# Cross-attention on 8 cores: Q in one run, the mask product in front of V, V begun with key chunk 0 alone

## The chip, the cores and the metric

One Trainium2 chip, all 8 of its cores. Each core takes one of the 8 batch entries and works alone; nothing is exchanged. The metric is the device time of the slowest core in microseconds (us), as the median over runs.

## The reference

Per batch entry: 112 text rows `x`, 375 audio rows (the "keys"), 512 features, 16 heads of 32. Everything is fp32.

```python
a = layer_norm(audio_kv) * gamma + beta          # 375 x 512
Q = x @ Wq.T;  K = a @ Wk.T;  V = a @ Wv.T       # split into 16 heads of 32
scores = einsum('bhtd,bhsd->bhts', Q, K) * 32**-0.5, masked by keys
out = einsum('bhts,bhsd->bhtd', softmax(scores), V) @ Wo.T
return x + tanh(gate) * out
```

## The kernel before

The kernel is written by hand for each engine: five instruction lists (PE = TensorE, ACT = ScalarE, DVE = VectorE, POOL = GpSimd, SP = the queue that issues the loads), tied by semaphores. An engine works its list strictly in the order in which it is written, so an instruction that waits holds everything behind it on its engine.

The 375 keys lie in three chunks of 128, 128 and 119 rows (`c` = 0, 1, 2; the first two are the "early" keys, the last the "late" ones), the 512 features in four blocks of 128 (`k` = 0..3). To get fp32 accuracy at the speed of one pass, each operand of the K and V products is split into a rounded high part and the rest as low part (`zt_hi`/`zt_lo`, `wv_hi`/`wv_lo`, `wk_hi`/`wk_lo`), and three products high·high, high·low, low·high are summed in PSUM (`part3`, L197 to L199; `project_early_v`, L227).

The way of a key chunk: its statistics on DVE (L513, L517, L521), the power -0.5 of the variance on POOL (`rstd`, L657), normalising on DVE (`normalise_z`, L526, chunk 1 in two halves) or, for chunk 2, on ACT (L419), then four transposes on PE (`transpose_z`, L218) into one PSUM bank for each block k, where gamma is multiplied in while ACT rounds the high part (`high_z`, L438) and DVE takes the low part (`low_z`, L537). Before the change both parts of a block are made for the two early chunks at once, 256 columns wide. The high part of Wv is rounded on ACT (`high_wv`, L443), its low part on DVE (`low_wv`, L546); for Wk that is POOL (`high_wk`, L669) and DVE (`low_wk`, L542).

PE's list: 58 matmuls on zeros (`keep_busy`, L357), transposes of chunks 0 and 1, six more matmuls on zeros (`FILL`), V of the early keys, then Q (L255), the mask product (L204, spreads the key mask to 112 rows), transposes of chunk 2 and K of quads 0 and 1 mixed with one another, the scores of quad 0 (L297), and from there K, scores, late V, transposes of the probabilities (L315), the product with V (L339) and the output projection in turn. That tail is not touched by the change. DVE's list begins as

```python
normalise_z(0, slice(0, D)); normalise_z(1, slice(0, HALF)); normalise_z(1, slice(HALF, D))
low_wv(0); low_z(0, False); low_wv(1); low_z(1, False); key_stats(2) ...
low_wv(3); low_z(3, False); low_wk(0)
for k in range(KB): low_z(k, True)          # late keys
low_wk(1); low_wk(2); low_wk(3)
```

The functions that the change touches, and what calls them:

Of the kernel before, what the change touches and what calls it, by code (L numbers as in the profile page):

```python
# [5 lines left out]
F32 = mybir.dt.float32  # L6
# [13 lines left out]
WARM_UP = 58  # L20
FILL = 6
WARM_COLS = 128
DMA = 16


def build(nc, x, xT, ctx_in, mask, wqT, wkT, wvT, woT, small, out):
# [18 lines left out]
    with ExitStack() as stack:  # L45
# [3 lines left out]
        def sem(name):  # L49
            return stack.enter_context(nc.semaphore(name))  # L50
# [46 lines left out]
        WARM_BANK = 2  # L97
        MASK_BANK = 2
        Q_BANK = 3
# [19 lines left out]
        bh_ready, bl_ready = sem("bh_ready"), sem("bl_ready")  # L119

        q_done, z_done, k_done, v_done = sem("q_done"), sem("z_done"), sem("k_done"), sem("v_done")
        s_done, t_done, o_done, y_done = sem("s_done"), sem("t_done"), sem("o_done"), sem("y_done")
# [17 lines left out]
        PT_BY_ACT = ((0, 0), (1, 0), (1, 2), (2, 1), (3, 0), (3, 2))  # L140
        PT_BY_DVE = tuple((q, c) for q in range(Q) for c in range(C) if (q, c) not in PT_BY_ACT)

        def wait_pt(eng, q, c):
# [8 lines left out]
        def _(sp):  # L152
# [29 lines left out]
            load_block(wq, wqT, 1, wq_loaded)  # L182
            load_block(wq, wqT, 2, wq_loaded)
            load_block(wk, wkT, 1, wk_loaded)
            load_block(wq, wqT, 3, wq_loaded)
            load_block(wk, wkT, 2, wk_loaded)
            load_block(wk, wkT, 3, wk_loaded)
            load_half_wo(0)
# [6 lines left out]
        def _(pe):  # L195
# [10 lines left out]
            def transpose_z(c):  # L206
                if c == 0:
                    pe.wait_ge(z_dve, 1)
                elif c == C - 1:
                    pe.wait_ge(z_act, 1)  # L210
                for k in range(KB):
                    if c == 1:

                        pe.wait_ge(z_dve, 2 + k // (KB // 2))
                    elif c == C - 1:

                        pe.wait_ge(zl_ready[k], 1)
                    mm = nc.tensor.transpose(banks[:, Z_BANKS[k], 128 * c:128 * c + KEYS[c]],  # L218
                                             z[0:KEYS[c], c, 128 * k:128 * (k + 1)], ident[0:KEYS[c], 0:KEYS[c]])
                    if c > 0:  # L220
                        mm.then_inc(z_done, 1)

            def project_early_v(k):

                def part(lhs, rhs, first, last):
                    for c in range(C - 1):
                        mm = nc.tensor.matmul(banks[:, V_BANKS[c], :], lhs[:, k, 128 * c:128 * (c + 1)], rhs[:, k, :],  # L227
                                              start=first, stop=last)
# [5 lines left out]
                part(zt_hi, wv_hi, k == 0, False)  # L234
                pe.wait_ge(wvl_dve, k + 1)
                part(zt_hi, wv_lo, False, False)
                pe.wait_ge(zl_ready[k], 1)
                part(zt_lo, wv_hi, False, k == KB - 1)

# [9 lines left out]
            def project_q(k):  # L249

                if k == 0:
                    pe.wait_ge(xt_loaded, DMA)
                pe.wait_ge(wq_loaded[k], DMA)
                for q in range(Q):
                    mm = nc.tensor.matmul(banks[:, Q_BANK, T * q:T * (q + 1)], wq[:, k, 128 * q:128 * (q + 1)], xt[:, k, :],  # L255
                                          start=(k == 0 and q == 0), stop=(k == KB - 1), skip_group_check=True)
                if k == KB - 1:
                    mm.then_inc(q_done, 1)

            def project_k(q, k):  # L260
                if q == 0:
                    if k == 0:
                        pe.wait_ge(bh_ready, 1)
                        pe.wait_ge(bl_ready, 1)
                    pe.wait_ge(zl_ready[k], 2)
                    pe.wait_ge(wkl_dve, k + 1)
                if k == 0:
                    if q < KB - 1:

                        pe.wait_ge(zl_ready[q], 2)  # L270
                    else:

                        pe.wait_ge(k_ready, 1)
# [6 lines left out]
            def scores(q):  # L280

                pe.wait_ge(k_ready, q + 1)
                for g in range(PER_QUAD):
                    h = PER_QUAD * q + g
                    earlier = [m for m in range(h) if S_BANKS[m] == S_BANKS[h]]
                    if h == 0:
                        pe.wait_ge(q_ready, 1)

                        pe.wait_ge(mask_ready, 1)
                        pe.wait_ge(v_ready, C - 1)  # L290
                        pe.wait_ge(zl_ready[KB - 1], 2)
                    if earlier:
# [75 lines left out]
            spread_mask()  # L368
            transpose_z(2)
            project_q(1)  # L370
            project_k(0, 0)
            project_k(1, 0)
            project_q(2)
            project_k(0, 1)
            project_k(1, 1)
            project_q(3)
            project_k(0, 2)
            project_k(0, 3)
            project_k(1, 2)
            project_k(1, 3)  # L380
            scores(0)
# [25 lines left out]
        def _(act):  # L407
# [22 lines left out]
            def copy_q():  # L430
                act.wait_ge(q_done, 1)
                nc.scalar.activation(q_sb[:, :, :], banks[:, Q_BANK, 0:Q * T], ACT.Copy).then_inc(q_ready, 1)

            def high_z(k, late):
                keys = slice(EARLY, S) if late else slice(0, EARLY)
# [54 lines left out]
            copy_v(1)  # L490
            copy_mask()
            copy_q()
# [17 lines left out]
        def _(dve):  # L510
# [18 lines left out]
            def low_beta():  # L529
                dve.wait_ge(bh_ready, 1)  # L530
                nc.vector.tensor_tensor(zt_lo[:, :, S:SE], small_sb[:, KB:2 * KB].unsqueeze(2), zt_hi[:, :, S:SE].bitcast(F32),
                                        ALU.subtract).then_inc(bl_ready, 1)

            def low_z(k, late):
                keys = slice(EARLY, S) if late else slice(0, EARLY)
                dve.wait_ge(zh_ready[k], late + 1)
                nc.vector.scalar_tensor_tensor(zt_lo[:, k, keys], banks[:, Z_BANKS[k], keys], small_sb[:, k:k + 1],  # L537
                                               zt_hi[:, k, keys].bitcast(F32), ALU.mult, ALU.subtract).then_inc(zl_ready[k], 1)
# [207 lines left out]
```

## Time and profile before

| | before |
|---|---|
| median of 3 runs | 50.16 us (50.06 to 50.35) |
| the profiled execution's own time | 50.08 us |
| its span on the slowest core (core 5) | 48.3 us |
| spans of all cores | 47.3 to 48.3 us |
| busy on core 5: PE, DVE, ACT, POOL | 43.5 (90%), 32.1 (67%), 24.4 (51%), 11.4 (24%) us |
| TensorE clock granted | 1.00 on seven cores, 0.993 on core 4 |

The span runs from the first to the last instruction of a core; 1.8 us of the execution's time lie around it. Times in a profile are counted from the start of a core's span. A core whose span is longer than the others' sets the metric, so each step below has to be read on several cores.

### The profile page before, as it was taken

The numbers are of one execution on the slowest core, as the hardware profiler recorded it, in microseconds if no ns is written. First come the engines' busy times: TensorE is split into PE (matmuls) and PEld (weight loads), VectorE is DVE, ScalarE is ACT, GpSimd is POOL, SyncE is SP. The second block draws the span as 40 slices with busy tenths as digits, with TensorE's granted clock in tenths as the row PEclk, the third lists the DMA queues.
The fourth block names the chain that finished last, engine by engine and source line by source line (L and its number), as shares of the span: only waits on it lengthen the run. The fifth ranks groups of instructions, "written<-read, shape, count | busy, mean of one in ns | idle before, by whom it ended". The sixth has DMA issues, their size and how long they took to land.

```text
span 48.2 us, 1072 instructions; the slowest of 8 cores (47.3 to 48.3 us)
## 1 busy us (share of the span) xinstructions
PE 43.5 (90%) x397; PEld 36.9 (77%) x397; DVE 32.1 (67%) x89; ACT 24.4 (51%) x65; POOL 11.4 (24%) x25
## 2 busy tenths in 40 slices
PE   2999947999999999999999999999999999999600
PEld 2999935878889799999578496555889999999400
DVE  0002996879955095952999999999998782771600
ACT  0550505996006397013009959599999966540000
POOL 4300163000283429793600002205020200000000
PEclk9999999999999999999999999999999999999999
DMA  0199989999998999930000000000000000000041
GB/s 0 31 246 297 207 236 292 303 310 326 318 206 247 360 321 350 335 114 19 0 0 0 7 0 7 14 0 0 0 0 0 0 0 0 14 0 0 0 131 60
DMA packets 3381, 5.72 MB, mean 119 GB/s; under 512 B 489, under 2 KB 841, under 8 KB 3376
## 3 DMA queue, kind: packets, MB, share of 16 engines
q1 hardware_dynamic: 3102, 5.54, 39.5%
q10 hardware_dynamic: 274, 0.12, 1.0%
q8 instruction: 3, 0.05, 0.4%
q14 instruction: 2, 0.02, 0.1%
HBM read 5.43 MB, written 0.23 MB: 117 GB/s over the span
## 4 chain that ended last, share of the span: by engine, by line
PE 77%; DMA 8%; DVE 6%; POOL 2%; issue 1%
PE banks L197 12%; PE banks L227 12%; PE banks L315 10%; PE banks L199 10%; PE banks L198 10%; DMA z<-ctx_in 8%; PE banks L255 7%; PE banks L297 7%; PE banks L339 5%; PE banks L218 3%; DVE stats L513 3%; POOL rstd L657 2%; DVE rows L592 1%; DVE z L526 1%; DVE mv L517 1%; PE banks L324 1%
## 5 line engine op out<-in xcount | busy, mean ns | idle before, releaser
L451 ACT ACTIVATE probs<-probs,nbias 112x375 f32<-112x375 f32 x16 | 9.5, 597 | 4.3 <-DVE nbias L564 4.3
L564 DVE CUSTOM_DVE_ANT_0 probs<-banks,mask_bias 112x375 f32<-112x375 f32 x16 | 7.8, 537 | 0.0
L357 PE MATMUL banks<-zeros 128*128 128x128 bf16 x64 | 6.2, 284 | 0.9 <-POOL zeros L681 0.9
L357 PEld LDWEIGHTS banks<-zeros 128*128 128x128 bf16 x64 | 5.9, 135 | 0.9 <-POOL zeros L681 0.9
L197 PE MATMUL banks<-zt_hi,wk_hi 128*128 128x376 f32 x16 | 5.8, 361 | 0.0
L199 PE MATMUL banks<-zt_hi,wk_lo 128*128 128x376 f32 x16 | 5.4, 335 | 0.0
L198 PE MATMUL banks<-zt_lo,wk_hi 128*128 128x376 f32 x16 | 5.3, 333 | 0.0
L513 DVE BATCH_NORM_STATS2 stats<-z 128x6 f32<-128x512 f32 (+1 forms) x3 | 2.1, 687 | 4.6 <-DMA z<-ctx_in 4.6
L315 PE MATMUL banks<-ident,probs 112*128 112x112 f32 (+1 forms) x48 | 5.1, 261 | 0.0
L315 PEld LDWEIGHTS banks<-ident,probs 112*128 112x128 f32 (+1 forms) x48 | 4.7, 140 | 0.4 <-issue 0.2
L678 POOL COPY row_inv<-inverse 112x128 f32<-112x128 f32 x4 | 1.9, 484 | 12.2 <-DVE inverse L570 12.2
L657 POOL TENSOR_TENSOR rstd<-var_eps,minus_half 128x1 f32<-128x1 f32 (+1 forms) x3 | 2.3, 783 | 9.8 <-DVE var_eps L521 9.8
L542 DVE TENSOR_TENSOR wk_lo<-wk,wk_hi 128x512 fp32r<-128x512 f32 x4 | 3.5, 888 | 1.6 <-POOL wk_hi L669 1.6
L255 PE MATMUL banks<-xt,wq 128*128 128x112 f32 x32 | 4.2, 273 | 0.0
L255 PEld LDWEIGHTS banks<-xt,wq 128*128 128x128 f32 x32 | 4.1, 191 | 0.1
L575 DVE COPY probs_t<-banks 128x448 f32<-128x448 f32 (+1 forms) x6 | 3.7, 624 | 0.7 <-PE banks L315 0.4
L438 ACT ACTIVATE zt_hi<-banks,small_sb 128x256 fp32r<-128x256 f32 (+1 forms) x8 | 2.9, 418 | 1.9 <-PE banks L218 1.9
L197 PEld LDWEIGHTS banks<-zt_hi,wk_hi 128*128 128x128 f32 x16 | 3.0, 188 | 1.1 <-issue 1.1
L537 DVE SCALAR_TENSOR_TENSOR zt_lo<-banks,small_sb,zt_hi 128x256 fp32r<-128x256 f32 (+1 forms) x8 | 3.0, 407 | 1.3 <-ACT zt_hi L438 1.2
L297 PE MATMUL banks<-k_sb,q_sb 32*112 32x375 f32 x32 | 3.6, 519 | 0.0
L669 POOL TENSOR_SCALAR wk_hi<-wk 128x512 fp32r<-128x512 f32 x4 | 3.0, 756 | 2.3 <-DMA wk<-wkT 2.3
L443 ACT ACTIVATE wv_hi<-wv 128x512 fp32r<-128x512 f32 x4 | 2.5, 636 | 1.8 <-DMA wv<-wvT 1.8
(64 smaller groups left out, 80.6 us busy)
## 6 DMA issues: line engine op xcount, KB each, us to landing
wv<-wvT SPq DMA_DIRECT2D x4, 256.0 KB, 5.9
wk<-wkT SPq DMA_DIRECT2D x4, 256.0 KB, 9.1
wq<-wqT SPq DMA_DIRECT2D x4, 256.0 KB, 7.8
wo<-woT SPq DMA_DIRECT2D x2, 512.0 KB, 10.9
z<-ctx_in SPq DMA_DIRECT2D x2, 256.0 KB, 3.9
z<-ctx_in SPq DMA_DIRECT2D x1, 224.0 KB
xt<-xT SPq DMA_DIRECT2D x1, 224.0 KB, 7.7
rows<-x SPq DMA_DIRECT2D x1, 224.0 KB, 11.7
```

Source lines behind the costliest of these rows:

```text
L197: nc.tensor.matmul(dst, lhs[0], rhs[0], start=first, stop=False)
L198: nc.tensor.matmul(dst, lhs[0], rhs[1], start=False, stop=False)
L199: return nc.tensor.matmul(dst, lhs[1], rhs[0], start=False, stop=last)
L227: mm = nc.tensor.matmul(banks[:, V_BANKS[c], :], lhs[:, k, 128 * c:128 * (c + 1)], rhs[:, k, :], start=first, stop=last)
L255: mm = nc.tensor.matmul(banks[:, Q_BANK, T * q:T * (q + 1)], wq[:, k, 128 * q:128 * (q + 1)], xt[:, k, :], start=(k == 0 and q == 0), stop ...
L297: mm = nc.tensor.matmul(banks[0:T, S_BANKS[h], 0:S], q_sb[lanes, q, :], k_sb[lanes, q, :], start=True, stop=True)
L315: mm = nc.tensor.transpose(banks[0:WIDE[c], PT_BANKS[n], T * g:T * (g + 1)], probs[:, h, 128 * c:128 * c + WIDE[c]], ident[0:T, 0:T])
L357: nc.tensor.matmul(banks[:, WARM_BANK, 0:WARM_COLS], zeros[:, 0:128], zeros[:, :], start=True, stop=True)
L451: nc.scalar.activation(probs[:, h, 0:S], probs[:, h, 0:S], ACT.Exp, bias=nbias[:, h:h + 1], scale=-1.0, accum_out=probs[:, h, S:SE]).then_ ...
L513: nc.vector.bn_stats(stats[0:KEYS[c], c, :], z[0:KEYS[c], c, :]).then_inc(stats_ready, 1)
L564: nc.vector.tensor_tensor_reduce(probs[:, h, 0:S], banks[0:T, S_BANKS[h], 0:S], mask_bias[:, :], -SCALE, -SCALE * LEAST_MAX, ALU.add, ALU. ...
L575: nc.vector.tensor_copy(probs_t[0:WIDE[c], q, c, :], banks[0:WIDE[c], PT_BANKS[n], 0:PER_QUAD * T]).then_inc(pt_dve, 1)
```

## The change

Four things. (1) The PE list drops the six `FILL` matmuls, puts the mask product behind the transposes of chunk 0, and projects block 0 of V for chunk 0 alone before the transposes of chunk 1, then for chunk 1. (2) Block 0 of the keys is rounded chunk by chunk: `high_first_z` and `low_first_z`, 128 columns wide, twice each, in place of one 256 wide. (3) The lists of ACT and DVE follow: `high_wv(1)` moves ahead of chunk 1's rounding, `copy_mask` ahead of `high_z(2)`, and on DVE `low_wv(0)` moves ahead of both halves of `normalise_z(1)`. (4) Q is projected in one run (only the transposes of chunk 2 stand between its first and second block), K of quads 0 and 1 follows whole, and the loads come in that order: xt, Wq 0 to 3, Wk 0 to 3, where Wk 0 stood ahead of xt and Wk 1 ahead of Wq 3.

```diff
 # SP
-            load_block(wk, wkT, 0, wk_loaded)
             sp.dma_start(xt[:, :, :], xT).then_inc(xt_loaded, DMA)
-            load_block(wq, wqT, 0, wq_loaded)
...
+            for k in range(KB):
+                load_block(wq, wqT, k, wq_loaded)
+            for k in range(KB):
+                load_block(wk, wkT, k, wk_loaded)
 # PE
+            def project_first_v(c):
+                def part(lhs, rhs, first):
+                    nc.tensor.matmul(banks[:, V_BANKS[c], :], lhs[:, 0, 128 * c:128 * (c + 1)], rhs[:, 0, :], start=first, stop=False)
+                pe.wait_ge(zh_ready[0], c + 1)
+                pe.wait_ge(wvh_act, 1)
+                part(zt_hi, wv_hi, True)
+                pe.wait_ge(wvl_dve, 1)
+                part(zt_hi, wv_lo, False)
+                pe.wait_ge(zl_ready[0], c + 1)
+                part(zt_lo, wv_hi, False)
...
             transpose_z(0)
+            spread_mask()
+            project_first_v(0)
             transpose_z(1)
-            keep_busy(FILL)
-            for k in range(KB):
+            project_first_v(1)
+            for k in range(1, KB):
                 project_early_v(k)
 # ACT
             high_wv(0)
-            high_z(0, False)
+            high_first_z(0)
+            high_wv(1)
+            high_first_z(1)
             high_z(1, False)
-            high_wv(1)
+            copy_mask()
             high_z(2, False)
...
 # DVE
+            def low_first_z(c):
+                keys = slice(128 * c, 128 * (c + 1))
+                dve.wait_ge(zh_ready[0], c + 1)
+                nc.vector.scalar_tensor_tensor(zt_lo[:, 0, keys], banks[:, Z_BANKS[0], keys], small_sb[:, 0:1],
+                                               zt_hi[:, 0, keys].bitcast(F32), ALU.mult, ALU.subtract).then_inc(zl_ready[0], 1)
...
             normalise_z(0, slice(0, D))
+            low_wv(0)
             normalise_z(1, slice(0, HALF))
+            low_first_z(0)
             normalise_z(1, slice(HALF, D))
-            low_wv(0)
-            low_z(0, False)
+            low_first_z(1)
             low_wv(1)
             low_z(1, False)
```

In the transposes of chunk 1, block 0 now also waits for `low_first_z(0)` (`zl_ready[0]`), because both touch one PSUM bank.

VectorE's list at the start of V, with what each instruction waits for in brackets (`wvh_act` counts the blocks of `wv_hi` that ACT has rounded, `rstd_ready` the chunks whose `rstd` POOL has made, `zh_ready0` the roundings of block 0). Before:

```order
L526 TENSOR_SCALAR z<-z,mv,rstd 128x512 [waits rstd_ready]
L526 TENSOR_SCALAR z<-z,mv,rstd 128x256 [waits rstd_ready] x2
L546 TENSOR_TENSOR wv_lo<-wv,wv_hi 128x512 [waits wvh_act]
L537 SCALAR_TENSOR_TENSOR zt_lo<-banks,small_sb,zt_hi 128x256 [waits zh_ready0]
L546 TENSOR_TENSOR wv_lo<-wv,wv_hi 128x512 [waits wvh_act]
L537 SCALAR_TENSOR_TENSOR zt_lo<-banks,small_sb,zt_hi 128x256 [waits zh_ready1]
```

After, the same stretch:

```order
L547 TENSOR_SCALAR z<-z,mv,rstd 128x512 [waits rstd_ready]
L573 TENSOR_TENSOR wv_lo<-wv,wv_hi 128x512 [waits wvh_act]
L547 TENSOR_SCALAR z<-z,mv,rstd 128x256 [waits rstd_ready]
L558 SCALAR_TENSOR_TENSOR zt_lo<-banks,small_sb,zt_hi 128x128 [waits zh_ready0]
L547 TENSOR_SCALAR z<-z,mv,rstd 128x256 [waits rstd_ready]
L558 SCALAR_TENSOR_TENSOR zt_lo<-banks,small_sb,zt_hi 128x128 [waits zh_ready0]
L573 TENSOR_TENSOR wv_lo<-wv,wv_hi 128x512 [waits wvh_act]
```

The low part of Wv's block 0, which waits for ACT's rounding of it, now stands ahead of both halves of chunk 1's normalising.

TensorE's list from the first transposes to the second block of V. Before:

```order
L218 MATMUL banks<-ident,z 128x128 x8
L357 MATMUL banks<-zeros 128x128 x6
L227 MATMUL banks<-wv_hi,zt_hi 128x512 x2
L227 MATMUL banks<-wv_lo,zt_hi 128x512 x2
L227 MATMUL banks<-wv_hi,zt_lo 128x512 x2
```

After:

```order
L217 MATMUL banks<-ident,z 128x128 x4
L203 MATMUL banks<-mask_row,ones 112x375
L227 MATMUL banks<-wv_hi,zt_hi 128x512
L227 MATMUL banks<-wv_lo,zt_hi 128x512
L227 MATMUL banks<-wv_hi,zt_lo 128x512
L217 MATMUL banks<-ident,z 128x128 x4
L227 MATMUL banks<-wv_hi,zt_hi 128x512
L227 MATMUL banks<-wv_lo,zt_hi 128x512
L227 MATMUL banks<-wv_hi,zt_lo 128x512
```

The transposes of chunk 1 now stand behind the three products of chunk 0, and so behind everything that those wait for.

SyncE's loads of Wk, xt and Wq. Before:

```order
L154 DMA wk<-wkT 128x512
L180 DMA xt<-xT 128x448
L154 DMA wq<-wqT 128x512 x3
L154 DMA wk<-wkT 128x512
L154 DMA wq<-wqT 128x512
L154 DMA wk<-wkT 128x512 x2
```

After:

```order
L182 DMA xt<-xT 128x448
L157 DMA wq<-wqT 128x512 x4
L157 DMA wk<-wkT 128x512 x4
```

Wk 0 moves from the first of these nine places to the sixth, Wk 1 from the sixth to the seventh; Wk 2 and Wk 3 keep theirs.

## Rows read from the trace of the kernel before

**Rows 1.** Spans and mean granted TensorE clock of the cores

```profile
core 2: 48.0 us, clock 1.000
core 3: 47.7 us, clock 1.000
...
core 5: 48.3 us, clock 1.000
```

**Rows 2.** Chain that ended last, core 5, in time order: start, us, what

```profile
9.00 0.34 PE banks L357 x6
9.33 5.74 PE banks L227 x24
15.07 0.88 PE banks L255 x8
15.95 0.29 PE banks L204
16.24 0.56 PE banks L218 x4
```

**Rows 3.** Timeline of TensorE, core 2: start, us, engine, instructions [idle before]

```profile
7.11 1.53 PE L218 MATMUL banks<-ident,z 128*128 128x128 f32 x8 [0.88 <-DVE z L526]
...
8.84 0.73 PE L227 MATMUL banks<-wv_hi,zt_hi 128*128 128x512 f32 x2
...
10.34 0.63 PE L227 MATMUL banks<-wv_hi,zt_hi 128*128 128x512 f32 x2
...
14.53 1.04 PE L255 MATMUL banks<-xt,wq 128*128 128x112 f32 x8
...
15.79 0.63 PE L218 MATMUL banks<-ident,z 119*128 119x119 f32 x4
```

**Rows 4.** Timeline of TensorE, core 2, K of quad 1's last blocks to the scores

```profile
22.14 0.33 PE L197 MATMUL banks<-zt_hi,wk_hi 128*128 128x376 f32 x1
...
22.66 0.33 PE L197 MATMUL banks<-zt_hi,wk_hi 128*128 128x376 f32 x1
...
23.27 0.90 PE L297 MATMUL banks<-k_sb,q_sb 32*112 32x375 f32 x8
```

**Rows 5.** Timeline of ScalarE, core 2

```profile
7.63 0.63 ACT L443 ACTIVATE wv_hi<-wv 128x512 fp32r<-128x512 f32 x1 [2.42 <-DMA wv<-wvT]
8.31 0.84 ACT L438 ACTIVATE zt_hi<-banks,small_sb 128x256 fp32r<-128x256 f32 x2
...
16.21 1.11 ACT L438 ACTIVATE zt_hi<-banks,small_sb 128x119 fp32r<-128x119 f32 x4 [1.26 <-PE banks L218]
```

**Rows 6.** Timeline of VectorE, core 2

```profile
7.41 0.73 DVE L526 TENSOR_SCALAR z<-z,mv,rstd 128x256 f32<-128x256 f32 x2 [0.45 <-POOL rstd L657]
8.29 0.69 DVE L546 TENSOR_TENSOR wv_lo<-wv,wv_hi 128x512 fp32r<-128x512 f32 x1 [0.15 <-ACT wv_hi L443]
...
16.61 1.09 DVE L537 SCALAR_TENSOR_TENSOR zt_lo<-banks,small_sb,zt_hi 128x119 fp32r<-128x119 f32 x4 [1.19 <-ACT zt_hi L438]
```

**Rows 7.** Timeline of GpSimd, core 2

```profile
6.51 0.86 POOL L657 TENSOR_TENSOR rstd<-var_eps,minus_half 128x1 f32<-128x1 f32 x1 [0.37 <-DVE var_eps L521]
...
16.70 0.62 POOL L669 TENSOR_SCALAR wk_hi<-wk 128x512 fp32r<-128x512 f32 x1 [2.01 <-DMA wk<-wkT]
17.98 1.42 POOL L669 TENSOR_SCALAR wk_hi<-wk 128x512 fp32r<-128x512 f32 x2 [0.66 <-DMA wk<-wkT]
```

**Rows 8.** Timeline of ScalarE, core 5

```profile
6.51 0.63 ACT L443 ACTIVATE wv_hi<-wv 128x512 fp32r<-128x512 f32 x1 [0.93 <-DMA wv<-wvT]
```

**Rows 9.** Timeline of VectorE, core 5

```profile
6.79 0.54 DVE L526 TENSOR_SCALAR z<-z,mv,rstd 128x512 f32<-128x512 f32 x1
7.77 0.73 DVE L526 TENSOR_SCALAR z<-z,mv,rstd 128x256 f32<-128x256 f32 x2 [0.44 <-POOL rstd L657]
```

**Rows 10.** Timeline of ScalarE, core 3

```profile
7.59 0.63 ACT L443 ACTIVATE wv_hi<-wv 128x512 fp32r<-128x512 f32 x1 [3.25 <-DMA wv<-wvT]
```

**Rows 11.** Timeline of TensorE, core 3, where V begins

```profile
8.64 0.73 PE L227 MATMUL banks<-wv_hi,zt_hi 128*128 128x512 f32 x2 [0.55 <-ACT zt_hi L438]
```

More of the change, by code:

```diff
@@ L20 @@
 WARM_UP = 58
-FILL = 6
 WARM_COLS = 128
@@ L97, in build @@
         WARM_BANK = 2
-        MASK_BANK = 2
+        MASK_BANK = 3
         Q_BANK = 3
@@ L119, in build @@
         bh_ready, bl_ready = sem("bh_ready"), sem("bl_ready")
+        first_z_done = sem("first_z_done")
         q_done, z_done, k_done, v_done = sem("q_done"), sem("z_done"), sem("k_done"), sem("v_done")
@@ L141, in build, with early_parts @@
         PT_BY_DVE = tuple((q, c) for q in range(Q) for c in range(C) if (q, c) not in PT_BY_ACT)
+        def early_parts(k):
+            return C - 1 if k == 0 else 1
         def wait_pt(eng, q, c):
@@ L214, in transpose_z @@
                         pe.wait_ge(z_dve, 2 + k // (KB // 2))
-                    elif c == C - 1:
-                        pe.wait_ge(zl_ready[k], 1)
+                    if c == C - 1 or c == 1 and k == 0:
+                        pe.wait_ge(zl_ready[k], c if k == 0 else 1)
                     mm = nc.tensor.transpose(banks[:, Z_BANKS[k], 128 * c:128 * c + KEYS[c]],
@@ L221, in transpose_z, with part @@
                         mm.then_inc(z_done, 1)
+                    elif k == 0:
+                        mm.then_inc(first_z_done, 1)
+            def project_first_v(c):
[8 more added lines that the diff above has]
+                part(zt_lo, wv_hi, False)
             def project_early_v(k):
-                def part(lhs, rhs, first, last):
+                def part(lhs, rhs, last):
                     for c in range(C - 1):
                         mm = nc.tensor.matmul(banks[:, V_BANKS[c], :], lhs[:, k, 128 * c:128 * (c + 1)], rhs[:, k, :],
-                                              start=first, stop=last)
+                                              start=False, stop=last)
                         if last:
@@ L233, in project_early_v @@
                 pe.wait_ge(wvh_act, k + 1)
-                part(zt_hi, wv_hi, k == 0, False)
+                part(zt_hi, wv_hi, False)
                 pe.wait_ge(wvl_dve, k + 1)
-                part(zt_hi, wv_lo, False, False)
+                part(zt_hi, wv_lo, False)
                 pe.wait_ge(zl_ready[k], 1)
-                part(zt_lo, wv_hi, False, k == KB - 1)
+                part(zt_lo, wv_hi, k == KB - 1)
             def project_late_v(k):
@@ L251, in project_q @@
                 if k == 0:
+                    pe.wait_ge(mask_ready, 1)
                     pe.wait_ge(xt_loaded, DMA)
@@ L264, in project_k @@
                         pe.wait_ge(bl_ready, 1)
-                    pe.wait_ge(zl_ready[k], 2)
+                    pe.wait_ge(zl_ready[k], early_parts(k) + 1)
                     pe.wait_ge(wkl_dve, k + 1)
@@ L268, in project_k @@
                     if q < KB - 1:
-                        pe.wait_ge(zl_ready[q], 2)
+                        pe.wait_ge(zl_ready[q], early_parts(q) + 1)
                     else:
@@ L287, in scores @@
                         pe.wait_ge(q_ready, 1)
-                        pe.wait_ge(mask_ready, 1)
                         pe.wait_ge(v_ready, C - 1)
-                        pe.wait_ge(zl_ready[KB - 1], 2)
+                        pe.wait_ge(zl_ready[KB - 1], early_parts(KB - 1) + 1)
                     if earlier:
@@ L362, in _ @@
             transpose_z(0)
+            spread_mask()
+            project_first_v(0)
             transpose_z(1)
-            keep_busy(FILL)
-            for k in range(KB):
+            project_first_v(1)
+            for k in range(1, KB):
                 project_early_v(k)
             project_q(0)
-            spread_mask()
             transpose_z(2)
[L370 to L380, printed above, removed]
+            for k in range(1, KB):
+                project_q(k)
+            for q in range(2):
+                for k in range(KB):
+                    project_k(q, k)
             scores(0)
@@ L432, in copy_q, with high_first_z @@
                 nc.scalar.activation(q_sb[:, :, :], banks[:, Q_BANK, 0:Q * T], ACT.Copy).then_inc(q_ready, 1)
+            def high_first_z(c):
+                keys = slice(128 * c, 128 * (c + 1))
+                act.wait_ge(small_loaded, DMA)
+                if c == 0:
+                    act.wait_ge(first_z_done, 1)
+                else:
+                    act.wait_ge(z_done, 1)
+                nc.scalar.activation(zt_hi[:, 0, keys], banks[:, Z_BANKS[0], keys], ACT.Identity,
+                                     scale=small_sb[:, 0:1]).then_inc(zh_ready[0], 1)
             def high_z(k, late):
@@ L532, in low_beta @@
                                         ALU.subtract).then_inc(bl_ready, 1)
+            def low_first_z(c):
+                keys = slice(128 * c, 128 * (c + 1))
+                dve.wait_ge(zh_ready[0], c + 1)
+                nc.vector.scalar_tensor_tensor(zt_lo[:, 0, keys], banks[:, Z_BANKS[0], keys], small_sb[:, 0:1],
+                                               zt_hi[:, 0, keys].bitcast(F32), ALU.mult, ALU.subtract).then_inc(zl_ready[0], 1)
             def low_z(k, late):
                 keys = slice(EARLY, S) if late else slice(0, EARLY)
-                dve.wait_ge(zh_ready[k], late + 1)
+                dve.wait_ge(zh_ready[k], early_parts(k) + late)
                 nc.vector.scalar_tensor_tensor(zt_lo[:, k, keys], banks[:, Z_BANKS[k], keys], small_sb[:, k:k + 1],
```

7 lines of the change are left out of this document (removed).

## The prediction

> **What bounds the kernel now.** I read the cores' spans first, because the metric is the slowest of eight: core 5 has 48.3 us, core 2 48.0, core 3 47.7, all at a granted clock of 1.00 [rows 1]. Then the chain that ended last. From the transposes of chunk 1 on it is TensorE alone, one instruction behind the other: the six fills 0.34, the 24 V products 5.74, a block of Q 0.88, the mask product 0.29, the transposes of chunk 2 0.56 [rows 2]. So every piece taken from TensorE's list is won, unless the piece behind it then waits for something. Third come the timelines of the other engines around the start of V, on more than one core. On core 5 Wv's block 0 is rounded early (from 6.51) [rows 8], before the keys are ready; on core 2 ScalarE sat idle until that block landed and rounded it from 7.63 to 8.26 [rows 5], on core 3 from 7.59 to 8.22 [rows 10]. V could begin at 8.84 and 8.64 there [rows 3, 11]. On core 2 the normalising of chunk 1 (7.41) was long done by then, and VectorE took up the low part of Wv's block 0 only at 8.29, after 0.15 of waiting for the rounding [rows 6]. That difference between the cores decides this change.
>
> **What is removed.** The fills, 0.34 in the chain [rows 2]: they stood between the transposes and the first V product, which waits for `zh_ready[0]` anyway, so they are worth less than that; I give them no term of their own and work out when V comes instead. The mask product, 0.29 [rows 2], leaves the stretch behind V; its new place is in the idle time before chunk 0 is rounded, so 0.29 is a real gain. Copying the mask moves in ScalarE's list to between two roundings that V needs later; ScalarE has room there: a block of V takes 1.50 on TensorE (8.84 to 10.34 [rows 3]), a block's roundings 0.63 and 0.42 [rows 5], and the copy is narrower than the 0.63 one, so nothing; without that room it would cost up to 0.63 once. `high_wv(1)` moves into ScalarE's idle time before chunk 1. xt and Wq come one load sooner and Q asks for them no sooner than now: nothing. The run of Q and then of K does the same 16 and 24 products as before with fewer changes between the two kinds; K's next pair starts 0.52 behind the last (22.14 to 22.66), and the step into another kind shows 0.61 (22.66 to 23.27) [rows 4], so a change costs about 0.1, and with four such changes turned into one I take 0.1 as gain (bounds 0 and 0.3).
>
> **What the new VectorE order does, core 2.** `low_wv(0)` keeps its time, 8.29 to 8.98, since it waits for the rounding of a block that lands no sooner. But both halves of chunk 1's normalising now stand behind it. Two halves take 0.73, so one is 0.41 and the next begins 0.32 after it; four narrow low parts of 119 columns take 1.09, so one is 0.34 at a pitch of 0.25 [rows 6]. First half 8.90 to 9.31, `low_first_z(0)` 9.22 to 9.56, second half 9.47 to 9.88. TensorE: the transposes of chunk 0 start at 7.11 [rows 3], the mask follows, ScalarE rounds chunk 0 behind Wv (8.17 to 8.48; four narrow ones take 1.11, one 0.31 [rows 5]), so V's very first product runs at 8.5, which is 0.3 sooner than before. The second waits for `wv_lo` until 9.03, the third for `low_first_z(0)` until 9.6, and chunk 1's transposes stand behind it: 9.9. Before, they were over when V began at 8.84. The first needs 0.33 to arrive, ScalarE rounds 10.27 to 10.58, the three products of chunk 1 run from 10.63 at 0.233 each (18 products from 10.34 to 14.53 [rows 3]) and 0.1 for the restart: block 1 of V begins at 11.4 where it began at 10.34 [rows 3]. **Loss 1.06.** The idle pieces that make it up: before the third product 0.35, the turn transposes, rounding, product 0.45, and the second one 0.27; the rest of VectorE keeps up (`low_wv(1)` then ends at about 11.6, wanted at 11.9).
>
> From there V, Q 0 and the late transposes run at their old pace: transposes of chunk 2 at 15.79 [rows 3] + 1.06 - 0.29 = 16.56. From there to the scores it was 23.27 - 15.79 = 7.48 [rows 3, 4]; less 0.1 that is 7.38, so scores at 23.94. **Core 2: +1.06 - 0.29 - 0.10 = +0.67, span 48.0 + 0.67 = 48.7.** Core 3: rounding ends 0.04 sooner, so block 1 of V at 11.36 against 8.64 + 1.50 = 10.14 [rows 10, 11]: +1.22 - 0.39 = +0.83, span 48.5. The other cores lie between this kind and the next.
>
> **Core 5**, where the block is early: rounding ends 7.14 [rows 8], chunk 0 is normalised 6.79 to 7.33 [rows 9], so `low_wv(0)` runs 7.25 to 7.94 without waiting, chunk 1's first half at 7.85 (was 7.77 [rows 9]), chunk 0's rounding 7.84 to 8.15, products 8.25 to 9.0, transposes 9.0, rounding 9.37 to 9.68, products from 9.73, block 1 of V at 10.5 against 9.20 + 1.50 = 10.7. The unknown here is `rstd` of chunk 1: it took 0.86 on GpSimd while chunk 0 was being normalised [rows 7], and the low part of Wv now follows that at once. If GpSimd goes first, VectorE loses up to 0.4. Bounds -0.2 and +0.2; with -0.39 from the rest the span is 47.7 to 48.1. The cores change places and core 2 is the slowest.
>
> **The K stretch.** `low_wk(0)` stands ahead of the four late low parts in VectorE's list, and Wk 0 now lands in the slot of the old Wk 1, which was rounded from 16.70 [rows 7]. So on core 2: rounding 16.70 to 17.32, `low_wk(0)` 17.36 to 18.05, late low parts 17.96 to 19.0 (they began at 16.61 [rows 6]), then `low_wk(1)` to `(3)` at a pitch of 0.60: 18.96, 19.56, 20.16 to 20.85. K of quad 0 comes in one go now, so its block 3 is asked for at 16.56 + 0.47 + 3 x 0.88 + 3 x 0.52 + 0.1 = 21.3. That holds by 0.45. Two roundings in a row took 1.42 where one takes 0.62 [rows 7], so they stretch each other; bounds 0 and 0.5 more on VectorE: end at 20.9 to 21.4. In the sum it costs 0 (bound 0.1), since V is already late. If V were not late, it would be the next limit: scores not before 20.9 + 5 x 0.52 + 0.1 = 23.6, up to 24.1, against 23.27.
>
> On the two engines the trace shows `rstd` at 0.86 and pairs of roundings at 1.42 [rows 7]. The Trainium skill, GPSIMD Engine Reference, Key points, says that GpSimd shares its SBUF interfaces with VectorE and contends with instructions that have two SBUF inputs or run in a two-port mode. `low_wv` and `low_wk` are of the first kind. By that rule the upper bounds above hold and core 2 comes to 48.8; by the rows' plain durations it is 48.7. The trace agrees with the rule in kind.
>
> **Sum.** Slowest core 48.3 before, 48.7 after: +0.4. The profiled execution had 50.08, so 50.5 by its own measure; the median lay 0.08 above it, which gives 50.6. A measurement of this kernel tells about 0.5% (0.25 us) from no change.
>
> **Rivals.**
> 1. *The K stretch alone binds* (V's delay smaller than I say, because Wv 0 lands earlier in most executions). For it: core 5's 6.51 [rows 8]. Against: two cores above at 7.6 [rows 5, 10]. Core 2's scores at 23.6 to 24.1 give +0.3 to +0.8 there, spans 48.3 to 48.8: 50.1 to 50.6. Chance 0.15.
> 2. *Faster: the start works as its list says.* On every slow core Wv 0 is there before chunk 0 is normalised; then all behave as core 5, and the mask's 0.29, the fewer changes and up to 0.2 at the start stay: spans at 47.7 to 48.1, time 49.5 to 49.9. It decides if the rounding of Wv 0 ends before about 7.3 on the cores that now have 7.6 to 7.63 as its start, and if Wk's low parts keep up. Chance 0.12.
> 3. *Gains and losses cancel*: slowest core at 48.1 to 48.4, since the core with the late keys is not the one with the late block; time 49.9 to 50.3. Chance 0.08.
> 4. *The clock falls*, because TensorE idles in several short pieces where it ran on. Against: 0.88 and 0.55 of idle left the clock at 1.00 on cores 2 and 3 [rows 1, 3, 11]. If the V products ran at 1.2 instead of 2.4 GHz, each would take twice 0.233; a third of the 18 gives +1.4, so 52. Chance 0.03.
>
> **How the numbers follow.** Forecast 50.6, own range 50.3 to 51.1 (upper end: core 2 with GpSimd's full price and the slowest of several nearly equal cores), chance 0.62. Slower by over 0.5%: 0.62 less 0.03, half of rival 1, rival 4, rounded to 0.72. Within: half of rival 1, most of rival 3: 0.16. Faster: 0.12. The range 50.1 to 51.1 leaves out rivals 2 and 4 and a little of 3.
>
> **What would show it.** Right: VectorE waits in front of `low_wv(0)` with chunk 1's halves behind it; on cores with a late Wv 0 three idle pieces on TensorE between the first V product and block 1, which begins at about 11.4; the mask product hidden; Q and K blocks at 0.88 and 0.52 as before. Wrong: block 1 of V at or before 10.4 on the slow cores; a wait inside K that is longer than 0.3; or a tail behind the scores that is not the old 24.7 (48.0 - 23.27) long.

## The result, and the profile after

The changed kernel takes **50.45 us** (median of 19, 50.13 to 52.12) against 50.14 (median of 19, 49.80 to 50.45) for the kernel before on the same chip: a ratio of 1.0059, interval 1.0035 to 1.0083, so 0.3 us slower. Ratios leave out executions in which one die ran at a lower clock; where those are so many that no ratio is left, I compare the mean span of the cores whose granted clock stayed at 0.999 or above.

The spans of the cores after, to be read beside [rows 1]:

```profile
core 1: 48.6 us, clock 0.991
core 2: 47.7 us, clock 1.000
core 3: 48.5 us, clock 1.000
core 4: 48.7 us, clock 1.000
core 5: 47.8 us, clock 1.000
...
core 7: 48.4 us, clock 1.000
```

Cores 2 and 5, the two slowest of the three in [rows 1], are now among the fastest (of the others, core 6 had 48.2 before and core 0 48.1). So the loss must be looked for on the cores that are slow now, and the cores must be sorted by what happened on them, not by their number. The first kind is core 4. Its chain that ended last, from where Wv's block 0 landed to the end of V (start, length, what):

```profile
7.68 0.64 ACT wv_hi L463
8.35 0.69 DVE wv_lo L573
9.04 0.33 DVE z L547
9.36 0.27 DVE zt_lo L558
9.68 0.50 PE banks L227
10.39 0.38 ACT zt_hi L451
10.80 0.97 PE banks L227 x3
11.78 4.19 PE banks L241 x18
```

In [rows 2], on a core where the block was early, this stretch belonged to TensorE alone. Now the chain walks over ScalarE and VectorE: rounding, low part, first half of chunk 1, low part of chunk 0. The timeline of TensorE on the same core answers to [rows 3]:

```profile
6.64 0.61 PE L217 MATMUL banks<-ident,z 128*128 128x128 f32 x4
7.18 0.36 PE L203 MATMUL banks<-mask_row,ones 1*112 1x375 bf16 x1
8.62 0.50 PE L227 MATMUL banks<-wv_hi,zt_hi 128*128 128x512 f32 x1 [1.08 <-ACT zt_hi L451]
9.09 0.49 PE L227 MATMUL banks<-wv_lo,zt_hi 128*128 128x512 f32 x1
9.68 0.50 PE L227 MATMUL banks<-wv_hi,zt_lo 128*128 128x512 f32 x1
10.02 0.60 PE L217 MATMUL banks<-ident,z 128*128 128x128 f32 x4
10.80 0.50 PE L227 MATMUL banks<-wv_hi,zt_hi 128*128 128x512 f32 x1 [0.19 <-ACT zt_hi L451]
...
11.61 0.63 PE L241 MATMUL banks<-wv_hi,zt_hi 128*128 128x512 f32 x2
...
23.98 0.90 PE L312 MATMUL banks<-k_sb,q_sb 32*112 32x375 f32 x8
```

The rounding ended at 8.31 and block 1 of V starts at 11.61, 3.30 later. The pieces forecast for a late block are there: a pause before the second product and another before the third, the transposes of chunk 1, a pause of 0.19, the second chunk's turn. The mask product lies in idle time and costs nothing. Core 5 is the kind where the block was early (rounding ended 7.18):

```profile
7.42 0.63 PE L217 MATMUL banks<-ident,z 128*128 128x128 f32 x4 [0.94 <-DVE z L547]
...
8.27 0.50 PE L227 MATMUL banks<-wv_hi,zt_hi 128*128 128x512 f32 x1
...
10.66 0.63 PE L241 MATMUL banks<-wv_hi,zt_hi 128*128 128x512 f32 x2
```

Its block 1 starts 3.24 after the transposes of chunk 0. Before, core 2 took the same 3.23 (7.11 to 10.34 [rows 3]). Starting with one chunk gains nothing even there: what is won by the early first product is handed back in the turn product, transposes, rounding, product.

Over the eight cores of this profile two sums give the start of block 1 to within 0.05: transposes of chunk 0 + 3.25, or end of the rounding of Wv 0 + 3.3, whichever is later. What follows is shorter than it was: from block 1 to the transposes of chunk 2 TensorE takes 5.07 on core 4 (11.61 to 16.68), where core 2 before took 5.45 (10.34 to 15.79 [rows 3]), and from there to the scores 7.30 (to 23.98), where it took 7.48.

The second kind of slow core had V early and lost its time later. Core 3, TensorE, K of quad 0:

```profile
18.68 0.42 PE L196 MATMUL banks<-zt_hi,wk_hi 128*128 128x376 f32 x1
...
19.55 0.41 PE L196 MATMUL banks<-zt_hi,wk_hi 128*128 128x376 f32 x1
...
20.57 0.41 PE L196 MATMUL banks<-zt_hi,wk_hi 128*128 128x376 f32 x1 [0.26 <-DVE wk_lo L569]
...
21.17 0.41 PE L196 MATMUL banks<-zt_hi,wk_hi 128*128 128x376 f32 x1
...
23.90 0.90 PE L312 MATMUL banks<-k_sb,q_sb 32*112 32x375 f32 x8
```

The blocks start 0.87, 1.02 and 0.60 apart, where the undisturbed pitch is 0.52. From K's first product to the scores that makes 5.22 where core 4 needs 4.28 (19.70 to 23.98): 0.94 lost. The bracket shows only 0.26 of it, because ends of matmuls are modelled; the differences of the starts are the safe reading. VectorE and GpSimd on core 3 at that time:

```profile
17.12 0.69 DVE L569 TENSOR_TENSOR wk_lo<-wk,wk_hi 128x512 fp32r<-128x512 f32 x1 [3.15 <-POOL wk_hi L697]
17.73 1.08 DVE L564 SCALAR_TENSOR_TENSOR zt_lo<-banks,small_sb,zt_hi 128x119 fp32r<-128x119 f32 x4
18.72 2.30 DVE L569 TENSOR_TENSOR wk_lo<-wk,wk_hi 128x512 fp32r<-128x512 f32 x3
```

```profile
16.46 3.42 POOL L697 TENSOR_SCALAR wk_hi<-wk 128x512 fp32r<-128x512 f32 x4 [2.03 <-DMA wk<-wkT]
```

Three low parts took 2.30, where the pitch of 0.60 that I had taken gives 1.88 (twice 0.60 and one of 0.68), and K asks for one every 0.52. But the pitch is not what sets core 3 apart. Core 2 began K at the same 18.68, its three low parts took the same 2.30, and its scores came 4.28 later. GpSimd, VectorE and TensorE on core 2:

```profile
15.44 0.62 POOL L697 TENSOR_SCALAR wk_hi<-wk 128x512 fp32r<-128x512 f32 x1 [1.01 <-DMA wk<-wkT]
```

```profile
17.70 2.30 DVE L569 TENSOR_TENSOR wk_lo<-wk,wk_hi 128x512 fp32r<-128x512 f32 x3
```

```profile
20.65 0.33 PE L198 MATMUL banks<-zt_hi,wk_lo 128*128 128x376 f32 x1
...
22.96 0.90 PE L312 MATMUL banks<-k_sb,q_sb 32*112 32x375 f32 x8
```

Wk 0 landed a microsecond later on core 3 (rounding from 16.46, not 15.44), and everything on VectorE behind it moved with it. Core 7 lost still more, 1.38: it began K earliest (18.08), and GpSimd, and with it VectorE, waited for the transfers of Wk's later blocks too.

```profile
19.16 1.69 DVE L569 TENSOR_TENSOR wk_lo<-wk,wk_hi 128x512 fp32r<-128x512 f32 x2 [0.51 <-POOL wk_hi L697]
```

```profile
18.46 1.25 POOL L697 TENSOR_SCALAR wk_hi<-wk 128x512 fp32r<-128x512 f32 x2 [0.93 <-DMA wk<-wkT]
```

Again two sums hold, on all eight cores to within 0.02: the scores start at K's first product + 4.28, or at the end of the last low part of Wk + 2.87, whichever is later. On core 3 the second gives 21.02 + 2.87 = 23.89, on core 7 20.85 + 2.87 = 23.72 (measured 23.74). On the cores at a clock of 1.00 of the later profiles with K in a run they hold to within 0.03.

The kernel before needed a new block of Wk far less often. TensorE before, core 3, the first product of blocks 0, 1 and 2 of K (each block serves both quads, and a block of Q stands between):

```profile
16.95 0.41 PE L197 MATMUL banks<-zt_hi,wk_hi 128*128 128x376 f32 x1
...
18.87 0.42 PE L197 MATMUL banks<-zt_hi,wk_hi 128*128 128x376 f32 x1
...
20.79 0.42 PE L197 MATMUL banks<-zt_hi,wk_hi 128*128 128x376 f32 x1
```

One every 1.92; only block 3 came 0.60 behind block 2. The last low part of Wk was ready at about the same time in both kernels (20.1 to 21.2 over the eight cores before, 20.0 to 21.0 after). What moved is the demand: on core 2 the first product with it stood at 21.98 before,

```profile
21.98 0.33 PE L199 MATMUL banks<-zt_hi,wk_lo 128*128 128x376 f32 x1
```

and stands at 20.65 now (above). From the scores on, every core takes 24.7 as before.

### The profile page after: what moved, and what is told of

Read it like the earlier page. It is cut to its first block, busy times and chain, and to the rows that moved or that the text cites. A ratio compares the mean times of both kernels' runs of the same rounds, so it can differ in the third digit from the quotient of the medians.

```text
span 48.7 us, 1065 instructions; the slowest of 8 cores (47.7 to 48.7 us)
## 1 busy us (share of the span) xinstructions
PE 43.6 (90%) x391; PEld 36.6 (75%) x391; DVE 31.4 (64%) x90; ACT 24.7 (51%) x66; POOL 11.2 (23%) x25
## 4 chain that ended last, share of the span: by engine, by line
PE 73%; DMA 12%; DVE 4%; ACT 2%; SPq 2%; issue 1%; ACTq 0%
DMA wv<-wvT 12%; PE banks L196 12%; PE banks L330 10%; PE banks L197 10%; PE banks L198 9%; PE banks L241 9%; PE banks L271 7%; PE banks L312 7%; PE banks L354 5%; PE banks L227 3%; SPq L164 2%; DVE wv_lo L573 1%; ACT wv_hi L463 1%; PE banks L217 1%; DVE rows L619 1%
## 5 line engine op out<-in xcount | busy, mean ns | idle before, releaser
L573 DVE TENSOR_TENSOR wv_lo<-wv,wv_hi 128x512 fp32r<-128x512 f32 x4 | 2.7, 682 | 2.2 <-ACT wv_hi L463 2.2
L569 DVE TENSOR_TENSOR wk_lo<-wk,wk_hi 128x512 fp32r<-128x512 f32 x4 | 3.0, 787 | 1.6 <-POOL wk_hi L697 1.6
L582 DVE TENSOR_SCALAR k_sb<-banks 128x375 f32<-128x375 f32 x4 | 2.4, 611 | 2.1 <-PE banks L198 2.1
L477 ACT ACTIVATE probs_t<-banks 128x448 f32<-128x448 f32 (+1 forms) x6 | 3.1, 542 | 0.4 <-PE banks L330 0.4
```

Of the source, the lines that this page charges most:

```text
L573: nc.vector.tensor_tensor(wv_lo[:, k, :], wv[:, k, :], wv_hi[:, k, :].bitcast(F32), ALU.subtract).then_inc(wvl_dve, 1)
```

## The experiments

The theory after the result: there are two losses, V's start on cores with a late Wv 0 and the K run on the others, and since the metric is the slowest core, either alone would show. The rivals: V's start alone is the loss, or VectorE's order in it; or the K run alone.

### The order on VectorE

```diff
             normalise_z(0, slice(0, D))
-            low_wv(0)
             normalise_z(1, slice(0, HALF))
-            low_first_z(0)
             normalise_z(1, slice(HALF, D))
+            low_wv(0)
+            low_first_z(0)
             low_first_z(1)
```

> The changed kernel with one thing undone: on VectorE both halves of chunk 1's normalising stand again ahead of the low part of Wv's block 0. My theory now (two losses of about equal size: the start of V serialised behind Wv's block 0 on cores where that block lands late, and the K stretch waiting for the low parts of Wk on others): on a late core the third product of chunk 0 comes 0.3 us sooner, on an early core the second one waits for the low part of Wv and block 1 of V begins 0.4 to 0.6 later, K-bound cores stay; so the time stays within 0.2 us of the changed kernel, ratio to the kernel before 1.002 to 1.009. Rival (the VectorE order alone carries the loss of 1.06 on late cores, as my prediction put it): the slowest core comes down to 48.1 to 48.3, ratio 0.996 to 1.001.

Measured: median 51.80 (50.63 to 52.18), with the granted clock at 0.81 for part of every execution, so no ratio. That begins only after 20 us; up to there the trace can be read. Core 4, where the rounding ended at 7.90:

```profile
8.21 0.50 PE L227 MATMUL banks<-wv_hi,zt_hi 128*128 128x512 f32 x1 [0.57 <-ACT zt_hi L451]
...
10.88 0.40 PE L241 MATMUL banks<-wv_hi,zt_hi 128*128 128x512 f32 x1
```

Block 1 comes 2.98 after the rounding instead of 3.30. So VectorE's order carries 0.3 of the delay on a core with a late block (core 4 is the only such core of this profile). On cores with an early one this order is worse: block 1 comes 3.89 behind the transposes of chunk 0 instead of 3.25 (core 1: 7.03 and 10.92), since the low part of Wv 0 now stands behind both halves of chunk 1's normalising, and these wait for its `rstd`. The rest of the delay isn't the order on VectorE. It goes away with the chunk-by-chunk start as a whole (1.94 instead of 2.98, next section); that chunk 1's transposes stand behind chunk 0's products on TensorE is how the trace reads, and no run moves these transposes alone. The forecast for this run as a time can't be judged, because of the clock.

### One part undone at a time

V's old start, the rest as changed, run on two chips. Both chunks go together and the fills are back; the wide rounding of block 0 and the old places of `high_wv(1)` and `low_wv(0)` come back with them and are not shown:

```diff
             transpose_z(0)
             spread_mask()
-            project_first_v(0)
             transpose_z(1)
-            project_first_v(1)
-            for k in range(1, KB):
+            keep_busy(FILL)
+            for k in range(KB):
                 project_early_v(k)
```

> The start of V and the roundings of block 0 as before the change (wide, chunk 1 transposed before any V product); the hidden mask product, the run of Q, the order of K and of the loads stay changed. Mine: V comes at its old time or earlier, Q and K are asked for sooner, and K's blocks 2 and 3 now wait for the low parts of Wk on many cores, so most of the 0.39 us is not seen: ratio 0.996 to 1.004, with gaps of 0.3 to 1.0 us between K products of quad 0 on some cores. Rival (the start of V is the only loss): 0.990 to 0.994, no gaps.

> The changed order of Q, K and loads with the old start of V, a second time. Mine: gaps of 0.3 to 1.0 us in K of quad 0 eat what the hidden mask gives: ratio 0.997 to 1.004 at a clock of 1.00. Rival (the start of V is the only loss): 0.990 to 0.994.

The old order of Q and K and the old order of their loads, the rest as changed (the diff shows TensorE's list only):

```diff
-            for k in range(1, KB):
-                project_q(k)
-            for q in range(2):
-                for k in range(KB):
-                    project_k(q, k)
+            project_q(1)
+            project_k(0, 0)
+            project_k(1, 0)
+            project_q(2)
...
```

> The changed kernel with Q, K and the loads in the old mixed order; the new start of V and the hidden mask stay. Mine: K no longer waits, but cores with a late Wv block still begin block 1 of V 3.3 us after its rounding ends, so the slowest core stays at 48.5 to 48.9: ratio 1.004 to 1.011. Rival (the K stretch is the loss): ratio 0.993 to 0.998.

> The changed start of V with the old order of Q, K and loads, a second time. Mine: no gaps in K; the loss on cores with a late Wv block and the 0.3 of the mask oppose each other: the slowest core at 48.2 to 48.8, ratio 0.999 to 1.008. Rival (the K stretch is the only loss): 0.992 to 0.996.

The kernel before with the mask product moved and nothing else:

```diff
             transpose_z(0)
+            spread_mask()
             transpose_z(1)
...
             project_q(0)
-            spread_mask()
             transpose_z(2)
```

> The kernel before with the mask product alone moved in front of the transposes of chunk 1 (and its copy with it). Both theories: it hides in idle time and the 0.29 us go from behind V: ratio 0.993 to 0.996. If the copy on ScalarE delays a rounding that V needs, 0.997 to 1.000.

> The kernel before with the mask product alone moved, a second time, since the granted clock fell in most of its first executions. Mine: at a clock of 1.00 the cores' spans are 0.3 to 0.4 us shorter than before, ratio 0.992 to 0.996. If the first runs' 1.02 came from the kernel and not from chip and clock, it is 1.01 or more again.

And the changed kernel beside them on the second chip:

> The changed kernel on the same chip as these three. If it keeps a clock of 1.00 it takes 50.3 to 50.6; it then shows whether a kernel beside it at 0.81 owes that to its own code.

Measured as times: old start 51.26 (ratio 1.0121, 1.0066 to 1.0177, from three executions, and in the profiled one the two slowest cores, 0 and 1, had a lowered clock, 0.988 and 0.982) and 50.58 (1.0085, 1.0028 to 1.0142). Old Q/K order 51.95 (1.0314, 1.0229 to 1.0400) and 51.78; the mask alone 51.31 and 51.13; the changed kernel again 51.74. In the last five nearly every execution had cores at a clock of 0.81 for a while, so their times, and that 1.0314, are the clock's and say little of the edits. One execution of each of the second chip's three kernels was free of it: 50.10, 49.63 and 50.55, where the kernel before had 50.14 (median of the undisturbed). One execution is no measurement. The cores at full clock are many more (mean span in us, number of cores; two values are two chips, and one execution each of the kernel before and of the mask kernel, 143 and 229 us long, is left out; why they were so long is not known). The upper left cell is the kernel before with only the mask product moved; 48.15 is from the executions of the result:

| V's start | Q and K mixed | Q, then K in a run |
|---|---|---|
| both chunks | 47.45 (10), 47.56 (35) | 48.05 (29), 48.12 (61) |
| chunk 0 alone | 47.91 (23), 47.88 (31) | 48.15 (123), 48.18 (18), 48.28 (23) |
| kernel before, mask behind V | 47.84 (64), 47.77 (85), 47.71 (23) | |

Means of one kernel differ by about 0.1 between chips, so 0.1 is what this table can tell. The mask alone gives about 0.25 (0.39 on one chip with 10 cores, 0.21 on the other). V's start alone costs 0.35, the run alone 0.55, and both together 0.6 to 0.7, not 0.9: a core that is late with V gives the low parts of Wk time, so each delay hides part of the other, as the "whichever is later" of the two sums says. That V's start is the whole loss is refuted, since taking it back leaves the kernel at 1.0085 with V at its old time. That the K run is the whole loss is refuted by these means only (the lower left cell against the upper left one), as the clock left no time for that kernel. Core 2 of the old start's profile on the second chip, TensorE and VectorE:

```profile
9.95 0.63 PE L223 MATMUL banks<-wv_hi,zt_hi 128*128 128x512 f32 x2
...
19.91 0.41 PE L193 MATMUL banks<-zt_hi,wk_hi 128*128 128x376 f32 x1 [0.27 <-DVE wk_lo L531]
...
20.95 0.41 PE L193 MATMUL banks<-zt_hi,wk_hi 128*128 128x376 f32 x1 [0.29 <-DVE wk_lo L531]
```

```profile
18.06 2.75 DVE L531 TENSOR_TENSOR wk_lo<-wk,wk_hi 128x512 fp32r<-128x512 f32 x3
```

Block 1 of V at 9.95, earlier than in [rows 3], and then 5.64 from K to the scores instead of 4.28. All eight cores of that profile lost between 0.4 and 1.4 there. With the old mix the same stretch (which then holds two blocks of Q) measured 6.06 or 6.07 on every core at full clock, also where V came late (core 2: block 1 at 11.34). The run with the old mix puts back the order of the products and the order of the loads together, and no run has one without the other. The traces speak for the products, since the last low part of Wk was ready at about the same time in both kernels. The old start also bears a late Wv 0 better: on core 4 of the old start's profile the rounding ended at 8.50 and block 1 came at 10.44, 1.94 later and not 3.30.

### The late low parts ahead of `low_wk(0)`

```diff
-            low_wk(0)
             for k in range(KB):
                 low_z(k, True)
+            low_wk(0)
             low_wk(1)
```

> The changed kernel with the four late low parts ahead of the low part of Wk's block 0 on VectorE. Mine: no core waits between K's blocks 0 and 1 of quad 0 (0.3 to 1.1 us on cores 3 and 7 of the changed kernel's profile), so the K-bound cores come down by 0.3 to 0.8 while those with a late Wv block stay at 48.5 to 48.7: ratio 1.002 to 1.006. Rival (the K stretch alone sets the slowest core): ratio 0.994 to 0.999.

Measured: 51.31 (50.66 to 53.03; the kernel before on that chip is slow for another reason, below), mean of cores at full clock 48.57 (33) against 48.28 (23) for the changed kernel on that chip: worse, where 0.3 to 0.8 less was expected on the cores that wait in K. From K to the scores 4.62 to 5.26 on all cores. Core 5, TensorE and VectorE:

```profile
20.47 0.41 PE L196 MATMUL banks<-zt_hi,wk_hi 128*128 128x376 f32 x1 [0.22 <-DVE wk_lo L569]
...
21.49 0.41 PE L196 MATMUL banks<-zt_hi,wk_hi 128*128 128x376 f32 x1 [0.27 <-DVE wk_lo L569]
```

```profile
17.73 3.62 DVE L569 TENSOR_TENSOR wk_lo<-wk,wk_hi 128x512 fp32r<-128x512 f32 x4
```

The order inside VectorE isn't the lever: four low parts now follow one another in 3.62, where a pitch of 0.60 gives 2.48, and the run asks for one every 0.52. With either order the last low part comes too late.

### Wv 0 loaded ahead of the keys' chunk 1

```diff
             load_keys(0)
-            load_keys(1)
             load_block(wv, wvT, 0, wv_loaded)
+            load_keys(1)
```

> The changed kernel with Wv's block 0 loaded ahead of the keys' chunk 1. Mine (late cores lose by the late block): its rounding ends before 7.3 us on every core, the first V product starts within 0.5 us of chunk 0's transposes everywhere, but chunk 1's keys land up to 0.8 later; block 1 of V begins at 10.3 to 10.9 on all cores in place of 10.0 to 11.6, and the cores' spread shrinks; what then ends last is the K stretch: ratio 0.998 to 1.005. Rival (VectorE's order and not the block's landing): no core gains, ratio 1.004 to 1.010.

Measured: 53.81 (53.21 to 54.45). The ratio to the kernel before, 0.9851 (0.9767 to 0.9935), is taken on a chip where that one runs at 54.5 (below); the changed kernel took 50.69 there. A miss: Wv 0 was there early, as intended, but the transposes of chunk 0 came at 8.0 to 9.3 where they came at 6.5 to 7.5, and the clock fell. The statistics of chunk 1 stand ahead of chunk 0's normalising in VectorE's list, and now waited for the keys (core 1: from 7.02, where they began at 4.62). Core 1, TensorE, and the windows of that core (columns: window, busy time and instructions of PE, PEld, DVE, ACT, POOL, granted clock, DMA share, GB/s):

```profile
8.79 1.09 PE L217 MATMUL banks<-ident,z 128*128 128x128 f32 x4 [2.37 <-DVE z L547]
```

```profile
8.75:12.16 3.41, 3.37 (x10) 2.35 (x11) 1.49 (x4) 0.89 (x2) 0.30 (x1) 0.50 1.05 284
12.16:15.57 3.41, 3.41 (x10) 2.55 (x10) 2.91 (x7) 2.87 (x7) 0.00 (x0) 0.50 0.97 297
```

After 2.37 us without a matmul the clock was at 0.50 for 6.8 us. This is the forecast's fourth rival, met at a longer idle time than the profiled execution of the changed kernel has (1.52 at most at the start of V); it costs more than the late block it was to mend.

### The two kernels on a third chip

> The kernel before, word for word, as a control for the granted clock of 0.81 that the first experiments showed from about 20.5 us on in pairs of cores. If that clock comes with the kernel's code, this one stays at 49.8 to 50.4 us and at a clock of 1.00; if it comes with the chip or with the place in the series, this one shows it too and takes 51 to 52.

> The changed kernel, word for word, as a second control. Clock from the code: 50.3 to 50.6 at 1.00, as in its first runs. Clock from the chip or the series: 51 to 52 in several of its runs.

Measured, beside each other and beside further runs of the kernel before (54.48, 54.07 to 54.88): the kernel before 54.72 (54.53 to 54.93), ratio to itself 1.008 (0.9975 to 1.0184); the changed kernel **50.69** (50.43 to 51.52), ratio **0.930** (0.922 to 0.938). Windows of core 0, the kernel before and then the changed one (columns as above):

```profile
6.00:12.00 6.00, 5.32 (x33) 4.13 (x31) 5.09 (x12) 3.98 (x8) 0.86 (x1) 1.00 0.95 299
...
16.00:30.00 14.00, 14.00 (x86) 12.14 (x86) 9.48 (x25) 5.95 (x17) 4.13 (x7) 0.81 0.35 116
```

```profile
16.00:30.00 14.00, 14.00 (x100) 11.67 (x98) 11.61 (x32) 7.36 (x22) 6.47 (x9) 1.00 0.34 118
```

Most of the difference is the granted clock. Where cores of the kernel before kept 1.00 on this chip, their mean span was 47.71 (23), the same as elsewhere, and still 0.6 below the changed kernel's 48.28.

## Why the prediction was right or wrong

The time (50.45 for 50.6) and the sign were right. The working was right for the cores with a late Wv 0, and wrong for those that wait in K. That one number fits both kinds is luck.

- **What is removed**: right, and a little more than forecast. From block 1 of V to the transposes of chunk 2 TensorE takes 0.38 less, where 0.29 was forecast for the mask product; from there to the scores 0.18 less, where 0.10 was (bounds 0 and 0.3). Q's and K's blocks keep their pitch where nothing waits. Moved alone, the mask product gives about 0.25 in the mean span.
- **VectorE's order and V's start on cores with a late block**: right in mechanism, small error in size. Forecast 3.14 from the rounding's end to block 1, measured 3.30: behind a pause the next instruction starts 0.34 later (9.68 to 10.02, 10.80 to 11.14) and not 0.233. The chain on core 4 goes through the instructions named. But the step gave VectorE's order too much weight. Undoing it wins back 0.3.
- **The sum for a late core**: +0.67 came out because its errors cancel. With [rows 3, 5] the measured pieces give +1.22 at the start of V (8.26 + 3.30 against 10.34), -0.38 and -0.18, which is +0.66.
- **The early cores**: forecast 10.5 for block 1 on core 5, measured 10.66 with the transposes where they were expected. The doubt about `rstd` fell away: `low_wv(0)` behind it took no longer than elsewhere (0.69). The error is the same pauses.
- **The K stretch**: this step failed. "In the sum it costs 0 (bound 0.1), since V is already late" was worked out for core 2 and carried over to all cores. It held on the two late ones, 1 and 4, and on cores 0 and 2, whose last low part of Wk was ready by 20.17 and 20.00. Cores 5 and 6 lost 0.14 and 0.22, cores 3 and 7 lost 0.94 and 1.38. "A wait inside K that is longer than 0.3" was named as a sign of error, and it was there. The limit itself was forecast well: scores at 23.6 to 24.1 where V is not late, measured 23.90 and 23.74. What was missing is that it is the limit on some cores while V is late on others; in all three profiles of the changed kernel cores lost over 0.9 there. The end of the low parts was forecast at 20.9 to 21.4 and came at 20.0 to 21.0. Where Wk lands, which decides between cores 2 and 3, had one value (16.70) and no spread; the roundings of Wk 0 began between 15.20 and 16.46.
- **The rule on the shared interfaces** was given an upper bound only. Three low parts took 2.30 on five of the eight cores, 0.42 more than at the pitch of 0.60, near the bound of 0.5. Rounding on GpSimd and low parts on VectorE stretched each other: on core 3 four roundings took 3.42, 0.86 each where one took 0.62 [rows 7]. The Trainium skill, GPSIMD Engine Reference, Key points, names this contention for VectorE instructions with two SBUF inputs. The trace agrees, and by it the bound should have been the value.
- **The rivals**: the first one's mechanism is real, but beside the forecast's and not instead of it. The second (faster) is refuted: even where Wv 0 is early V begins no sooner. The third (49.9 to 50.3) didn't come. The fourth (52, chance 0.03) was very likely met in 3 of the 19 executions, where one core had a mean clock of 0.966, a span of 49.9 to 50.2, and the time was 51.7 to 52.1. No trace of them was kept, but the cores with 0.966 in the profile of the run with Wv 0 first (5 and 6) had a clock of 0.50 for some 3.4 us at the start of V. Later runs with the chunk-by-chunk start and the keys in their old place show such a core (0.96 to 0.97 and a span of 49.7 or more) in 7 of 37 executions; the kernel before, the mask alone and the old start show none in 79.
- **Slowest core** 48.7 as forecast, but of two kinds of cores that came out nearly equal (48.7 and 48.5), which the sum did not know.

## What to carry to other kernels

Before joining blocks into a run, compare how often the run asks for each input with how often its producers deliver one, under contention: here three of the four blocks of Wk were needed 1.92 us apart, then all of them 0.52 apart, and VectorE delivers one every 0.6 at best and three in 2.3 to 2.75 beside a busy GpSimd. A step that is "hidden because something else is late" must be priced on the cores where that thing is not late; with a metric of the slowest of eight, each kind of core needs its own sum. Starting a product early on part of its input pays only if what stands behind it in the same queue does not have to wait for it. And the landing of a block can differ between cores by a microsecond, as it did here, so a limit that depends on it is met on some of them.

## What the runs showed of the hardware

**A third level of the clock.** Beside 1.00 and 0.50 the records show 0.81, on pairs of cores (0 and 1, 2 and 3, and so on), sometimes on both pairs of a die and often on one. On one chip the kernel before fell to it at 12.2 to 13.4 us on six of the eight cores of the profile, and stayed there to the end, while cores 6 and 7 kept 1.00. Of its 19 executions beside the result none took over 50.45; on the first two chips of the experiments it showed a pair with a lowered mean clock in 1 of 11 and 9 of 17. Most of the experiments there showed it more often; in their profiles it came mostly from about 20.5 us on, for 3 or 15 us. The Trainium skill, TensorE: Matmul & The Clock Gate, Part 1, describes a peak-current limit at 13/16 that takes a die when three of its cores run dense matmuls. The level agrees (0.81); that a current limit is the cause no run here shows. That it takes the whole die does not: in the profile just named cores 4 and 5 fell and cores 6 and 7 of the same die did not, and the measurement decides. Which detail of a kernel brings it on is open: the two kernels have nearly the same products in the first 12 us, and one fell while the other didn't. So the answer to "which kernel is faster" is 1.0059 on the chip of the result and 0.930 on this one, and both are true. The first is what the change does to the work, the second what the lower clock made of it.

**Arrival of one block.** Among the cores of one execution the rounding of Wv 0 ended between 6.69 and 8.31, at other cores each time. That spread, and not the mean, decides an order which pays for a late block in full.
